# Cross attention: a unit's attention is turned between the halves of the preceding output product; tile 0's residual and statistics later on VectorE

## The diff under test

It computes the same values. The attention of unit u is turned in step u + 2 instead of u + 3, and the turn stands between the two halves of the output product of unit u - 1. ScalarE and VectorE take its high and low parts at the end of that step. The two residual additions of tile 0 stay in step 7, but move behind unit 5's division and the low part of unit 6's exponentials. Tile 0's statistics move from step 7 to the end of step 8, and its normalisation on ScalarE from step 8 to step 9. In the expert's end, the turn of tile 1's weighted rows comes before the second product of tile 0.

```diff
--- before.py
+++ after.py
@@ -757,9 +757,10 @@
 NH = 2 * R
 UNITS = GP * QT
 TURN_P, WEIGH, OUT = range(1, 4)
+TURN_ATT = WEIGH
 LAST = UNITS - 1
 SPLIT_AT_UNIT = {0: (2,), 1: (3,), 2: (4,), 3: (5,), 4: (6, 7)}
-LN3_UNIT = GP + OUT
+LN3_UNIT, LN3_STATS = GP + OUT, GP + OUT + 1
 LN3_LOW = LAST + OUT
 
 
@@ -868,8 +869,8 @@
         ]
         place = {use: (i, n, bank) for i, (bank, uses) in enumerate(bank_uses) for n, use in enumerate(uses)}
         x_order = [("y", t, n) for t in range(QT) for n in range(2)] + [("ln", 0, n) for n in range(2)]
-        for s in range(UNITS + OUT):
-            x_order += [("att", s - OUT, 0)] * (0 <= s - OUT < UNITS) + [("p", s - TURN_P, 0)] * (0 <= s - TURN_P < UNITS)
+        for s in range(UNITS + TURN_ATT):
+            x_order += [("p", s - TURN_P, 0)] * (0 <= s - TURN_P < UNITS) + [("att", s - TURN_ATT, 0)] * (0 <= s - TURN_ATT < UNITS)
             if s == 0:
                 x_order += [("ln", 1, n) for n in range(2)]
         x_order += [("ln3", t, n) for t in range(QT) for n in range(2)] + [("wh", t, 0) for t in range(QT)]
@@ -1234,19 +1235,18 @@
                     mm = pe.transpose(bank[:, i * P:(i + 1) * P], att[:, t, k * P:(k + 1) * P], idf[:])
                 mm.then_inc(x_full, 1)
 
-            def project_out(u):
+            def project_out(u, n):
 
                 t, gp = divmod(u, GP)
                 pe.wait_ge(wout_lo, 2 * gp + 2)
                 wait_turned(pe, ("att", u, 0))
-                for n in range(2):
-                    bank = claim("out", t, n) if gp == 0 else place["out", t, n][2]
-                    terms = []
-                    for k in (2 * gp, 2 * gp + 1):
-                        terms += three([c[:, k, t * P:(t + 1) * P] for c in oT2], [p[k][:, n * S:(n + 1) * S] for p in wout])
-                    mm = products(bank[:], terms, first=(gp == 0), last=(gp == GP - 1))
-                    if gp == GP - 1:
-                        mm.then_inc(out_full, 1)
+                bank = claim("out", t, n) if gp == 0 else place["out", t, n][2]
+                terms = []
+                for k in (2 * gp, 2 * gp + 1):
+                    terms += three([c[:, k, t * P:(t + 1) * P] for c in oT2], [p[k][:, n * S:(n + 1) * S] for p in wout])
+                mm = products(bank[:], terms, first=(gp == 0), last=(gp == GP - 1))
+                if gp == GP - 1:
+                    mm.then_inc(out_full, 1)
 
             def expert_rows(t):
                 bank = claim("rows", t, 0)
@@ -1332,11 +1332,7 @@
             for gp in range(3):
                 project_queries(0, gp)
             for s in range(UNITS + OUT):
-                if s == OUT:
-                    scores_cross(s)
-                if 0 <= s - OUT < UNITS:
-                    transpose_att(s - OUT)
-                if s < UNITS and s != OUT:
+                if s < UNITS:
                     scores_cross(s)
                 if s == 0:
                     transpose_z("ln", 1)
@@ -1349,17 +1345,23 @@
                 if s + 3 < UNITS:
                     project_queries(*divmod(s + 3, GP))
                 if 0 <= s - OUT < UNITS:
-                    project_out(s - OUT)
+                    project_out(s - OUT, 0)
+                if 0 <= s - TURN_ATT < UNITS:
+                    transpose_att(s - TURN_ATT)
+                if 0 <= s - OUT < UNITS:
+                    project_out(s - OUT, 1)
             expert_rows(0)
             pe.wait_ge(c_free, UNITS)
             fill_end(WARM_EXPERT[0], psC)
             transpose_z("ln3", 1)
             fill_end(WARM_EXPERT[1], psC)
             expert_rows(1)
-            for t in range(QT):
-                transpose_wh(t)
-                for n in range(2):
-                    expert_out(t, n)
+            transpose_wh(0)
+            expert_out(0, 0)
+            transpose_wh(1)
+            expert_out(0, 1)
+            for n in range(2):
+                expert_out(1, n)
 
         @block.scalar
         def _(act):
@@ -1514,11 +1516,9 @@
             wout_high(1)
             queries(0, 2)
             for s in range(UNITS + OUT):
-                if 0 <= s - OUT < UNITS:
-                    high_att(s - OUT)
                 if 0 <= s - TURN_P < UNITS:
                     high_p(s - TURN_P)
-                if s == LN3_UNIT + 1:
+                if s == LN3_STATS + 1:
                     normalise_first()
                 if s == LN3_LOW:
                     lay_z("ln3", 0)
@@ -1530,6 +1530,8 @@
                     wout_high(k)
                 if s + 3 < UNITS:
                     queries(*divmod(s + 3, GP))
+                if 0 <= s - TURN_ATT < UNITS:
+                    high_att(s - TURN_ATT)
             lay_z("ln3", 1)
             turn_wh(0)
             turn_wh(1)
@@ -1825,32 +1827,32 @@
             late_low(3)
             low_queries(0, 1)
             for s in range(UNITS + OUT):
-                if 0 <= s - OUT < UNITS:
-                    low_att(s - OUT)
                 if s < UNITS:
                     less_max(s)
                 if s == 0:
                     low_queries(0, 2)
                     for n in range(2):
                         low_z("ln", 1, n)
-                if s == LN3_UNIT:
-                    for n in range(2):
-                        add_cross(0, n)
                 if 0 <= s - WEIGH < UNITS:
                     divide_cross(s - WEIGH)
                 if 0 <= s - TURN_P < UNITS:
                     u = s - TURN_P
                     low2(("p", u, 0), [p[:, u % 2] for p in pT], view=4)
-                if s == LN3_UNIT:
-                    for n in range(2):
-                        half_stats(dve, ch, norm["bn"][:, 0, :], xt[:, 0, :], n)
-                    seed_of(QT, 0)
-                    dve.tensor_scalar(norm["less"][:, 0:1], norm["mv"][:, 0, 0:1], norm["seed"][:, 0:1], -1.0, ALU.mult, ALU.mult).then_inc(z3_scale, 1)
                 if s == LN3_LOW:
                     for n in range(2):
                         low_z("ln3", 0, n)
                 if s + 3 < UNITS:
                     low_queries(*divmod(s + 3, GP))
+                if s == LN3_UNIT:
+                    for n in range(2):
+                        add_cross(0, n)
+                if 0 <= s - TURN_ATT < UNITS:
+                    low_att(s - TURN_ATT)
+                if s == LN3_STATS:
+                    for n in range(2):
+                        half_stats(dve, ch, norm["bn"][:, 0, :], xt[:, 0, :], n)
+                    seed_of(QT, 0)
+                    dve.tensor_scalar(norm["less"][:, 0:1], norm["mv"][:, 0, 0:1], norm["seed"][:, 0:1], -1.0, ALU.mult, ALU.mult).then_inc(z3_scale, 1)
             for n in range(2):
                 add_cross(1, n)
                 half_stats(dve, ch, norm["bn"][:, 1, :], xt[:, 1, :], n)
```

## The computation

```python
# cross attention, q = layernorm(x), 32 heads in 8 groups, context of 64 rows
scores = einsum('bghnd,bgsd->bghns', query, key) / D_HEAD ** 0.5
attention = softmax(where(mask, scores, min))
out = einsum('bghns,bgsd->bghnd', attention, value)
x = x + out.reshape(b, n, D_MODEL) @ w_out.T
# expert of rank 16, one of 8 by the largest logit
z = layernorm(x)
logits = einsum('bsd,ed->bse', z, route_w)
h = einsum('bsd,erd->bser', z, A)
x = x + einsum('bser,eor->bso', one_hot(top1) * top * h, Bw)
```

## Where the time went without the edit

| | |
|---|---|
| time, median of 3 runs | 281.83 us (275.23 to 283.44) |
| profiled execution, its own time | 276.69 us |
| span of its slowest core (core 2); all cores | 274.6 us; 269.3 to 274.6 us |
| busy in that span: PE, DVE, ACT, POOL | 220.4, 211.3, 156.2, 139.1 us |
| pipeline steps s = 0 to 10 on PE | about 204 to 258.8 us |
| mean granted clock on PE, core 2, 239.4 to 246.0 us; 246.0 to 250.4 us | 0.99; 0.63 |
| last output product ends; last add on DVE starts | 258.8 us; 271.44 us |

### Its profile

The page is one execution under the profiler, slowest core; times in us unless marked ns, Lnnn a source line. Parts: engine busy times, 40 slices in busy tenths (PEclk is TensorE's granted clock), DMA queues, the critical chain, the costliest instruction groups (busy, mean ns, idle before and its releaser), DMA issues.

```text
span 274.6 us, 5529 instructions; the slowest of 8 cores (269.3 to 274.6 us)
## 1 busy us (share of the span) xinstructions
PE 220.4 (80%) x2178; PEld 142.3 (52%) x2178; DVE 211.3 (77%) x402; ACT 156.2 (57%) x250; POOL 139.1 (51%) x164
## 2 busy tenths in 40 slices
PE   5501279996967688899998978789989999979984
PEld 2101266442422245676775646545979975734651
DVE  0749984799789999986899989795896744691774
ACT  0395673954447899945896785544827644340210
POOL 0002894787502274974688688613298749011030
PEclk9999999997999979975999999799999999998999
DMA  5999999000089631222224339382000000000004
GB/s 108 311 341 296 316 319 310 20 0 0 0 243 231 232 101 47 80 79 77 79 79 126 107 86 322 132 271 113 4 2 2 0 2 2 0 0 2 0 0 154
DMA packets 11612, 31.55 MB, mean 115 GB/s; under 512 B 4162, under 2 KB 4546, under 8 KB 10948
## 3 DMA queue, kind: packets, MB, share of 16 engines
q1 hardware_dynamic: 11008, 31.07, 36.4%
q10 hardware_dynamic: 580, 0.14, 0.2%
HBM read 30.14 MB, written 1.05 MB: 114 GB/s over the span
## 4 chain that ended last, share of the span: by engine, by line
PE 34%; DVE 29%; ACT 6%; issue 2%; DMA 1%; SPq 0%; DVEq 0%
PE a_psO L1142 8%; DVE a_nm L1634 8%; DVE a_lo L1638 7%; PE a_psM L1142 4%; PE a_psM L1168 3%; PE a_psM L1052 2%; PE a_psS L1080 2%; DVE a_raw L1658 2%; PE a_psC L1142 2%; DMA a_st<-a_ms 1%; PE a_psC L1109 1%; DVE a_pt L1687 1%; DVE wq_lo L1652 1%; DVE wq_late_lo L1667 1%; PE a_psS L1153 1%
## 5 line engine op out<-in xcount | busy, mean ns | idle before, releaser
L1562 POOL TENSOR_TENSOR a_lo<-a_pt 128x512 f16<-128x512 f32 x34 | 39.5, 1173 | 29.7 <-ACT a_pt L1385 29.6
L1385 ACT ACTIVATE a_pt<-a_psS 128x512 f32<-128x512 f32 x64 | 36.7, 587 | 15.1 <-PE a_psS L1080 14.8
L1634 DVE TENSOR_REDUCE a_nm<-a_psM 128x1 f16<-128x512 f32 x60 | 39.8, 685 | 5.8 <-PE a_psM L1052 5.5
L1080 PE MATMUL a_psS<-a_st 97*128 97x512 f16 x64 | 26.1, 407 | 4.7 <-ACT a_pt L1385 3.0
L1094 PE MATMUL a_psO<-heads,a_pt 128*128 128x33 f16 x256 | 26.3, 183 | 2.0 <-DVE xt L1646 2.0
L1638 DVE TENSOR_TENSOR a_lo<-a_pt 128x512 f16<-128x512 f32 x30 | 26.7, 908 | 0.0
L1052 PE MATMUL a_psM<-a_st 96*128 96x512 f16 x60 | 24.0, 412 | 3.3 <-DVE a_nm L1634 3.0
L1094 PEld LDWEIGHTS a_psO<-heads,a_pt 128*128 128x128 bf16 x256 | 22.6, 100 | 7.4 <-issue 3.7
L1096 PE MATMUL a_psO<-heads,a_lo 128*128 128x33 f16 x256 | 25.9, 181 | 0.0
L1095 PE MATMUL a_psO<-heads,a_pt 128*128 128x32 f16 x256 | 25.9, 180 | 0.0
L1095 PEld LDWEIGHTS a_psO<-heads,a_pt 128*128 128x128 bf16 x256 | 21.6, 100 | 4.9 <-issue 1.4
(11 more groups left out here) (307 smaller groups left out, 706.7 us busy)
## 6 DMA issues: line engine op xcount, KB each, us to landing
p_raw_q<-wqT SPq DMA_DIRECT2D x8, 512.0 KB, 23.0
a_raw<-woT SPq DMA_DIRECT2D x8, 512.0 KB, 3.6
xt<-x SPq DMA_DIRECT2D x4, 512.0 KB, 8.6
Wo<-wo_nat SPq DMA_DIRECT2D x4, 512.0 KB, 22.6
a_raw<-wq SPq DMA_DIRECT2D x4, 512.0 KB, 6.7
a_pt<-wout SPq DMA_DIRECT2D x4, 512.0 KB, 7.1
a_raw<-wout SPq DMA_DIRECT2D x3, 512.0 KB, 8.4
p_nat_k<-wk_nat SPq DMA_DIRECT2D x1, 1024.0 KB, 13.2
```

Source lines behind the costliest of these rows:

```text
L1080: pe.matmul(psS[step % 2][:], st[0:97, g % ST_RING, 0, c * P:(c + 1) * P], st[0:97, g % ST_RING, 1 + pr, :], start=True, stop=True).then_i ...
L1385: act.activation(pt[:, h % 3, c, :], psS[step % 2][:], ACT.Exp).then_inc(s_free, 1)
L1562: ins = pool.tensor_tensor(lo[:, h % 3, c, :], pt[:, h % 3, c, :], pt_hi[h % 3][:, c, :], ALU.subtract)
L1634: dve.tensor_reduce(nm[:, g % 2, t, pr:pr + 1], bank_of(w)[0][:], AX.X, ALU.max, negate=True).then_inc(m_free, 1)
```

## On the chip

New time over old: 0.9888, so faster.

The kernel with the change took 273.46 us, median of 5 runs (271.85 to 287.25); the kernel before, run beside it, took 276.91 us, median of 5 (274.90 to 283.44). The ratio of the two is 0.9888, 95% interval 0.9846 to 0.9930: faster by about 3.1 us, which is within 2%. The ratio leaves out executions like the two of the changed kernel above 281 us, in which one or more cores had a lower mean granted clock (0.85 to 0.91).

The account below looks back on a forecast made before the run. TensorE was taken as gapless until about 240 us, then waiting on VectorE. Waits -2.3, end -0.4 and clock -0.7 us made -3.4 us, from 276.69 and 275.23 us to 272.8 us, between 269.0 and 279.5 us.

Parts of the forecast that it names:

- Where the change can act: Cross attention: only from step 7 on, where query projections are gone and TensorE waits for turned units' low parts on VectorE.
- Moving a turn there from one step to another saves nothing: Cross attention until about 240 us: TensorE is busy without a gap, so moving a turn there gains nothing.
- The waits before the output products: Cross attention from step 7: waits of 2.1 us before two output products, within 3.0 us together; net -2.3 us.
- the new wait for unit 7's division behind the statistics: Step 9: TensorE was expected to wait about 0.7 us, as the division now stands behind the statistics.
- The longest wait, 1.40 us: Unit 5's turn, low part and the statistics queue behind two residual additions of 1.41 us; the earlier turn covers it.
- The end: Expert's end: turn and copy of tile 1's weighted rows run under tile 0's second product, -0.4 us.
- The clock: Product at 246.01 us took 4.34 instead of 2.75 us; a fuller TensorE wins up to 1.6 us, 0.7 counted.
- The sum: Whole kernel: waits -2.3 us, end -0.4 us and clock 0.7 us give -3.4 us, to about 272.8 us.
- The way to a slower time: Later statistics hold back normalised tile and unit 7 over 3 us, a product's clock falls: about 278 us; chance 0.04 slower.

## Review

### Why the prediction was right, and where it was wrong

A unit is one of the eight pieces of the cross attention. "Turned" means transposed on TensorE; ScalarE then copies the high part of the turned unit out, VectorE subtracts to get the low part, and the output product on TensorE waits for both.

**The outcome and its cause.** The change made the kernel about 3.1 us faster (ratio 0.9888, interval 0.9846 to 0.9930). From the first query product to the last addition it took 74.66 us instead of 77.69 us, and three parts make up that 3.03 us. The main cause is VectorE's order: with tile 0's residual and statistics moved and nothing else, that stretch took 75.80 us, 1.89 us less, and the kernel was faster at a ratio of 0.9880. The turn between the halves adds 0.49 us to that (75.31 us with both), and the reordered end of the expert 0.65 us (0.63 us in its own stage). The turn alone gave 1.16 us. The order and the turn do not add up (1.89 + 1.16 = 3.05 us, together 2.38 us), and most of the difference fits a wait that only both together have: 0.61 us for unit 7's division, which then stands behind the statistics. For the rest they remove different waits. With the order alone TensorE's waits of 0.25 and 1.40 us became one of 0.30 us, and 0.66 and 0.59 us stayed; with the turn alone these two went, and the first two became 1.44 and 0.55 us.

**Where the change can act: right, with a wrong reason.** The prediction put the gain into step 7 and later, and the whole gain of the cross attention lies there (18.69 to 15.86 us). Its reason was that the query projections are gone from there on. They are gone earlier: before the change the last one ended at 226.7 us (core 4), ahead of steps 5 and 6, and these two steps had no wait. What begins with step 7 is tile 0's residual additions and statistics on VectorE.

**"Moving a turn there from one step to another saves nothing", before step 7: true, but it cost 0.4 us.** Steps 5 and 6 together grew from 8.96 to 9.37 us. After half a product, 1.3 us, the turn comes 0.2 us before VectorE has divided. With the turn behind both halves the two steps took 8.96 us again. The prediction put this at nothing.

**The waits before the output products go: right, but the net size was partly luck.** All 3.0 us of waits that the prediction counted went, and the new wait for unit 7's division behind the statistics was 0.61 us where 0.7 us was forecast. Net, the cross attention gained 2.42 us, forecast 2.3 us. Two terms that the prediction left out nearly cancelled: from the scores of unit 7 on 2.83 us were gained instead of 2.3 us, and steps 5 and 6 lost 0.41 us. The extra 0.5 us is idle time that no bracket showed. The recorded waits are not all of the idle time: from the scores of unit 7 on TensorE has about 14.7 us of work to issue (scores 0.87, two turns of exponentials 0.88, three weighings 1.08, three turns 0.66, eight half products of 1.29, the tile's turn 0.88), so it stood idle for 4.0 of 18.69 us before, of which 2.9 us are recorded, and for 1.2 of 15.86 us after, of which 0.6 us are.

**The longest wait, 1.40 us: the wrong piece was stressed.** The prediction said that unit 5's low part and the statistics queued behind the two residual additions, and removed the wait by the earlier turn. In VectorE's queue the additions (1.41 us) and the statistics (2.1 us) both stood ahead of the low part. With the statistics alone moved, and the additions and the turn left where they were, the wait was gone and 1.53 us were gained; moving the additions too brought 0.36 us more. So the additions alone do not make the wait. Both belong to it all the same: by the durations either is long enough, and the statistics read what the additions write, so the additions can't go behind the low part without them. They do matter once the turn comes a step earlier: with the turn alone moved, TensorE waited 1.44 us for the division behind them, and 0.55 us for the low part behind the statistics. Whether the whole change needs the additions moved was not run. Before the change, on core 2, the statistics' first row, their last row, the low part of unit 5, and its high part on ScalarE:

```profile
243.39 1.28 DVE L81 BATCH_NORM_STATS2 bn<-xt 128x6 f32<-128x512 f32 x2
...
245.32 0.21 DVE L1848 TENSOR_SCALAR less<-mv,seed 128x1 f32<-128x1 f32 x1
245.45 0.41 DVE L1695 TENSOR_TENSOR a_st<-a_psS,a_st 128x256 f16<-128x256 f32 x1
...
243.40 0.38 ACT L1428 ACTIVATE a_st<-a_psS 128x256 f16<-128x256 f32 x1 [1.80 <-PE a_psS L1234]
```

VectorE works in its order: the low part started at 245.45 us, right behind the statistics, though its high part had been ready since 243.78 us. The Trainium skill, TensorE: Matmul & The Clock Gate, in its section on the array's architectural detail, calls VectorE's queue strictly first in, first out; the trace agrees.

**The end: right way, too small.** Forecast 0.4 us, measured 0.63 us. The forecast took only the recorded wait of 0.37 us for the copy, and the gap was 0.15 us longer than recorded. The first product of tile 1 now starts 1.94 us after that of tile 0 instead of 2.46 us, 0.52 us less, and the other 0.1 us lies between it and the last addition: its first row took 1.13 us behind the wait and takes 1.02 us now.

```profile
262.45 1.13 PE L1269 MATMUL a_psM<-bw_whole,a_whT 128*128 128x512 f32 x2 [0.37 <-ACT a_whT L1466]
...
263.42 0.27 PE L1264 MATMUL a_psS<-id,a_wh 128*128 128x128 f32 x1
...
263.53 1.02 PE L1269 MATMUL a_psM<-bw_whole,a_whT 128*128 128x512 f32 x2
...
264.39 1.02 PE L1269 MATMUL a_psO<-bw_whole,a_whT 128*128 128x512 f32 x2
```

(TensorE after: the turn of tile 1, L1264, between the two products of tile 0, L1269, and then the first product of tile 1 with no wait recorded.)

**The clock: misread, and not shown to be part of the gain.** The prediction counted 0.7 us for a TensorE that no longer falls to the lower clock, out of 1.6 us on the profiled core, and said that the other cores show no such drop. One does: on core 0 the same product, behind the same wait, took 4.44 us.

```profile
240.66 4.44 PE L1142 MATMUL a_psO<-heads,a_st 128*128 128x512 f16 x12 [1.40 <-DVE a_st L1695]
```

From unit 7's scores to the end of the last output product these two cores took 20.3 us instead of 18.69 us. After the change no core of the profiled execution had a drop in that part. Core 2 was the slowest core of the profiled execution before, so there the drop did lengthen the kernel, by 1.6 us: its stretch was 79.27 us. But the timed gain, 3.1 us, is already explained by the 3.03 us of cores that had no drop. The interval of the ratio is about 1.2 us wide to either side, so a part of the 0.7 us can't be excluded; nothing timed shows it. Nor is it shown that removing the wait keeps the clock up: with the turn alone moved a wait of 1.44 us was left in the same step, and none of the 16 cores of its two profiled executions had a drop there.

**The sum.** The total of 3.4 us was near the timed 3.1 us partly by luck: the clock's 0.7 us did not show, while the cross attention gave 0.1 us and the end 0.2 us more than forecast. The predicted time has a small slip besides: 3.4 us off the middle of 276.69 and 275.23 us is 272.6 us, not 272.8 us.

**The way to a slower time did not come.** The prediction feared that the later statistics would hold back the normalised tile and unit 7 by over 3 us. Holding the statistics back two low parts delayed the normalised tile, but its second half was ready at 250.02 us (248.50 us and 1.52 us of ScalarE for both halves) and TensorE turned the tile only from 250.66 us on.

### What to carry to other kernels

When an engine in the middle of a pipeline does both hand-over work and work whose result is needed late, put the late work behind every hand-over first, and measure each piece by itself; here the order on VectorE alone gave 1.89 of the 2.4 us that the cross attention gained, and the statistics, right ahead of the awaited low part, gave 1.53 us of it. A hand-over placed in the middle of a neighbour's work should come when its input is ready: after a half product of 1.3 us it lost 0.2 us a step, after both halves, 2.6 us, it lost nothing there but left too little cover behind it, and waits of 0.30, 0.66 and 0.86 us came. Where core spans scatter by several us, measure from one instruction to another on every core: here that repeated to 0.1 us on cores without a clock drop, and settled steps that the timing couldn't.

### What the runs showed of the hardware

In these traces the recorded waits of TensorE are about 0.15 us too short, and one of under 0.2 us is not recorded at all. Six matmuls of 512 columns are drawn 1.46 us long and let the next start after 1.29 us (215 ns each), and idle time is counted from the drawn end. With VectorE's order alone moved, gaps of 0.45, 0.83 and 0.75 us stood in the list as 0.30, 0.66 and 0.59 us; in the change three turns took 0.43 instead of 0.22 us (0.42 to 0.43 each) beside no recorded wait. The distance between starts, or the chain of work, shows them.

The granted clock dropped on single cores, while others with the same work and waits kept it. Before the change it fell in one and the same place on two of eight cores, the output product of unit 5, right behind 1.40 us of idle time: on core 2 it was 0.63 on average from 246.0 to 250.4 us, so partly at 1.2 and partly at 2.4 GHz, and the twelve matmuls took 4.34 us; on core 0 it was 0.73 from 242.0 to 246.0 us, and they took 4.44 us. The six other cores, behind the same 1.40 us, kept 1.00 and took 2.75 us. With the turn alone moved, 1.44 us of idle time in the same step was followed by no drop on any of 16 cores.
